# A two-dimensional convolution by generated filters: another way for the first filters to reach their partitions

## The edit

Channel 0's first filter no longer goes by DRAM. TensorE makes its row on all 128 partitions (column 0 of the last weights, broadcast), VectorE multiplies it by the decay, and four DMAs (two from SyncE's queue, two from ScalarE's) copy windows from partitions 0, 4, 8 and 12 of `row0` to 32 partitions each. The other seven filters of the first turn are stored 16 times in DRAM, and each copy serves 8 partitions; the full table is still stored for the later turns. In the first pair the low filter product is moved behind the low x product, and each waits for its own part. The last warm-up has 16 products in place of 30.

```diff
-WARM_LAYER = (6, 8, 8, 30)
+WARM_LAYER = (6, 8, 8, 16)
+SOURCES = 4
+COPIES = 16
+COPY_PITCH = 50240
...
+        row0_bank = psy[:, 1, 0, 0, :]
+        def windows(source):
+            group = P // SOURCES
+            row = row0[4 * source:4 * source + 1, :]
+            src = bass.AP(row.tensor, row.offset + group * source, [row.ap[0], [1, group], [1, S]])
+            return t_stage[group * source:group * source + group, 0, 0, :], src
...
+            sp.dma_start(decay0[:, :], decay[0, :].partition_broadcast(P)).then_inc(tables_landed, 16)
...
+            sp.wait_ge(row0_ready, 2)
+            for source in range(SOURCES // 2):
+                dst, src = windows(source)
+                sp.dma_start(dst, src).then_inc(t_first_landed, 16)
             sp.wait_ge(rows_ready, 3)
+            for f in range(2):
+                rows = grow[C * f:C * f + TURN, :]
+                src = bass.AP(rows.tensor, rows.offset, [rows.ap[0], [0, COPIES], [1, GROW]])
+                dst = bass.AP(gfirst.tensor, f * TURN * GROW, [[GROW, TURN], [COPY_PITCH, COPIES], [1, GROW]])
+                sp.dma_start(dst, src).then_inc(first_rows_stored, 16)
             sp.dma_start(grev, grow[:, :]).then_inc(rows_stored, 16)
-            sp.wait_ge(rows_stored, 16)
-            first = bass.AP(grev.tensor, 0, [[1, P], [1, S]])
-            sp.dma_start(t_stage[:, 0, 0, :], first).then_inc(t_first_landed, 16)
-            second = bass.AP(grev.tensor, C * GROW, [[1, P], [1, S]])
-            sp.dma_start(t_stage[:, 0, 1, :], second).then_inc(t_landed[0], 16)
-            load_t(0, 1)
+            def load_first(c, f):
+                group = P // COPIES
+                src = bass.AP(gfirst.tensor, (f * TURN + c) * GROW, [[COPY_PITCH + group, COPIES], [1, group], [1, S]])
+                return sp.dma_start(t_stage[:, c, f, :], src)
+            sp.wait_ge(first_rows_stored, 32)
+            load_first(0, 1).then_inc(t_landed[0], 16)
+            for f in range(2):
+                load_first(1, f).then_inc(t_landed[1], 16)
             load_x(0, 4)
-            load_t(0, 2)
+            for f in range(2):
+                load_first(2, f).then_inc(t_landed[2], 16)
             load_side(0, 2)
             load_x(0, 5)
             load_side(0, 3)
-            load_t(0, 3)
+            for f in range(2):
+                load_first(3, f).then_inc(t_landed[3], 16)
...
+                    if l == LAYERS:
+                        pe.matmul(row0_bank[:, t], weights[l][halves[0], 0:1].broadcast_to([ORDER, P]),
+                                  hidden[halves[0], t], start=h == 0, stop=h == 1).then_inc(row0_product, 1)
...
-            def product(ps, hi, lo, raw, c, f):
+            def product(ps, hi, lo, raw, c, f, first=False):
                 pe.matmul(ps, hi, t_hi[:, c, f, :], start=True, stop=False)
+                pe.matmul(ps, lo, t_hi[:, c, f, :], start=False, stop=False)
+                if first:
+                    pe.wait_ge(first_split, 1)
                 pe.matmul(ps, hi, t_lo[:, c, f, :], start=False, stop=False)
-                pe.matmul(ps, lo, t_hi[:, c, f, :], start=False, stop=False)
+                if first:
+                    pe.wait_ge(first_raw, 1)
                 return pe.matmul(ps[:, 0:H], raw, t_raw[:, c, f, :], start=False, stop=True)
...
                 if first:
-                    pe.wait_ge(first_split, 1)
+                    pe.wait_ge(first_hi, 1)
...
-            act.wait_ge(t_first_landed, 16)
+            act.wait_ge(row0_ready, 2)
+            for source in range(SOURCES // 2, SOURCES):
+                dst, src = windows(source)
+                act.dma_start(dst, src).then_inc(t_first_landed, 16)
+            act.wait_ge(t_first_landed, 16 * SOURCES)
             nc.scalar.copy(t_hi[:, 0, 0, :], t_stage[:, 0, 0, :]).then_inc(first_hi, 1)
-            nc.scalar.copy(t_raw[:, 0, 0, :], t_stage[:, 0, 0, H:S]).then_inc(first_hi, 1)
+            nc.scalar.copy(t_raw[:, 0, 0, :], t_stage[:, 0, 0, H:S]).then_inc(first_raw, 1)
...
-            dve.wait_ge(tables_landed, 32)
+            dve.wait_ge(tables_landed, 48)
+            dve.wait_ge(row0_product, 2)
+            nc.vector.tensor_tensor(backwards(row0[:, 0:S]), row0_bank, decay0[:, :], ALU.mult).then_inc(row0_ready, 1)
...
-            dve.wait_ge(first_hi, 2)
+            dve.wait_ge(first_hi, 1)
```

More of the change, by code:

```diff
@@ L53, in build_program @@
     TURNED = [c for c in range(TURN) if KINDS[c] == "T"]
+    gfirst = nc.dram_tensor("first_filters_reversed", (COPIES, COPY_PITCH), F32, kind="Internal").ap()
     grev = nc.dram_tensor("filters_reversed", (P, GROW), F32, kind="Internal").ap()
@@ L77, in build_program @@
         grow = sb("grow", [P, GROW])
+        row0 = sb("row0", [P, GROW])
+        decay0 = sb("decay0", [P, S])
         idle = sb("idle", [P, 2 * S], mybir.dt.bfloat16)
@@ L108, in build_program @@
         rows_stored = sem("rows_stored")
+        first_rows_stored = sem("first_rows_stored")
+        row0_product = sem("row0_product")
+        row0_ready = sem("row0_ready")
         x_landed = [sem(f"x_landed{q}") for q in range(PAIRS)]
@@ L114, in build_program @@
         first_hi = sem("first_hi")
+        first_raw = sem("first_raw")
         first_split = sem("first_split")
@@ L247, in stage1 @@
                         mm = product(psz[:, s, a, jc, :], x_hi[:, s, a, j], x_lo[:, s, a, j],
-                                     x_raw[:, q, a, 1, j], c, 0)
+                                     x_raw[:, q, a, 1, j], c, 0, first and a == 0 and jc == 0)
                     mm.then_inc(z_product, 1)
@@ L300, in split_t @@
             def split_t(i, c):
-                act.wait_ge(t_landed[c % TURN], 16 * (i + c // TURN + 1))
+                act.wait_ge(t_landed[c % TURN], 16 * (i + c // TURN + (2 if c % TURN else 1)))
                 k = c % TURN
@@ L350, in _ @@
             nc.vector.memset(grow[:, S:GROW], 0.0).then_inc(rows_ready, 1)
+            nc.vector.memset(row0[:, S:GROW], 0.0).then_inc(row0_ready, 1)
             dve.wait_ge(nets_landed, 16)
```

## What the kernel has to compute

```python
def _implicit_filter(z, w1, b1, w2, b2, w3, b3, wo, freq, t, deltas):
    h = jnp.sin(freq * (z @ w1 + b1))
    h = jnp.sin(freq * (h @ w2 + b2))
    h = jnp.sin(freq * (h @ w3 + b3))
    h = h @ wo
    decay = jnp.exp(-t * jnp.abs(deltas))
    return h * decay
...
# x is (4, 64, 256, 256) f32, z is (1, 256, 33), ORDER = 64, L = 256
hx = _implicit_filter(z, Xw1, Xb1, Xw2, Xb2, Xw3, Xb3, Xwo, Xfreq, t, deltas)
hy = _implicit_filter(z, Yw1, Yb1, Yw2, Yb2, Yw3, Yb3, Ywo, Yfreq, t, deltas)
k = jnp.einsum('ijk,imk->ijmk', hx, hy)[0]
k = jnp.transpose(k, (2, 0, 1))
fft_size = 2 * L
k_f = jnp.fft.rfft2(k, s=(fft_size, fft_size)) / fft_size
u_f = jnp.fft.rfft2(x.astype(jnp.float32), s=(fft_size, fft_size))
y = jnp.fft.irfft2(u_f * k_f, s=(fft_size, fft_size))[..., :L, :L]
out = y + x * bias[:, None, None]
```

## The kernel as it stood

| what | value |
| --- | --- |
| time, median of 3 runs | 589.33 us (589.32 to 589.59) |
| the profiled execution's own time | 589.23 us |
| its span in the profile | 587.4 us |
| TensorE matmul (PE) busy | 579.9 us, 99% |
| VectorE (DVE) / ScalarE (ACT) busy | 474.6 us, 81% / 272.3 us, 46% |
| share of PE in the chain that ended last | 96% |
| DMA moved | 218.86 MB, mean 373 GB/s |
| granted TensorE clock, mean | 0.999 |

### One profiled run, no edit

The page is one execution under the profiler, slowest core; times in us unless marked ns, Lnnn a source line. Parts: engine busy times, 40 slices in busy tenths (PEclk is TensorE's granted clock), DMA queues, the critical chain, the costliest instruction groups (busy, mean ns, idle before and its releaser), DMA issues.

```text
span 587.4 us, 11738 instructions
## 1 busy us (share of the span) xinstructions
PE 579.9 (99%) x3800; PEld 520.4 (89%) x3801; DVE 474.6 (81%) x745; ACT 272.3 (46%) x521; POOL 0.2 (0%) x4
## 2 busy tenths in 40 slices
PE   7999999999999999999999999999999999999997
PEld 3799999999999999999999999999999999999996
DVE  5588888888888888888888888888888888888885
ACT  2354454454454454454454454454454454454441
POOL 0000000000000000000000000000000000000000
PEclk9999999999999999999999999999999999999999
DMA  6899999999999999999999999999999999999943
GB/s 241 240 389 416 417 416 416 403 389 393 402 365 408 382 389 382 395 389 387 384 400 374 392 388 393 380 391 393 383 394 384 398 384 380 391 385 386 402 162 143
DMA packets 73304, 218.86 MB, mean 373 GB/s; under 512 B 7376, under 2 KB 24016, under 8 KB 73296
## 3 DMA queue, kind: packets, MB, share of 16 engines
q1 hardware_dynamic: 73296, 218.76, 97.6%
HBM read 151.42 MB, written 67.31 MB: 372 GB/s over the span
## 4 chain that ended last, share of the span: by engine, by line
PE 96%; DVE 1%; DMA 1%; ACT 0%; issue 0%; DVEq 0%
PE psz L233 19%; PE psy L268 15%; PE psy L270 15%; PE psy L269 15%; PE psz L232 10%; PE psz L230 10%; PE psz L231 10%; DMA t_stage<-filters_reversed 1%; DMA nets<-networks 0%; DVE angle L359 0%; PE psz L224 0%; DMA filters_reversed<-grow 0%; DVE nearly L376 0%; DVE partly L371 0%; ACT hidden L298 0%; DVE whole L367 0%
## 5 line engine op out<-in xcount | busy, mean ns | idle before, releaser
L320 ACT CAST z_hi<-psz 128x512 fp32r<-128x512 f32 x256 | 150.2, 587 | 290.9 <-PE psz L233 290.9
L411 DVE TENSOR_TENSOR z_lo<-psz,z_hi 128x512 fp32r<-128x512 f32 x256 | 176.4, 690 | 82.9 <-ACT z_hi L320 82.9
L428 DVE SCALAR_TENSOR_TENSOR y_out<-x_side,bias_bc,psy 128x512 f32<-128x512 f32 x256 | 190.1, 743 | 14.6 <-PE psy L270 0.5
L233 PE MATMUL psz<-t_raw,x_raw 128*128 128x128 f32 x1024 | 196.7, 273 | 0.0
L230 PE MATMUL psz<-t_hi,x_hi 128*128 128x256 f32 x512 | 175.5, 343 | 0.5 <-DVE t_lo L436 0.5
L268 PE MATMUL psy<-z_hi,t_hi 128*128 128x512 f32 x384 | 162.2, 422 | 0.0
L233 PEld LDWEIGHTS psz<-t_raw,x_raw 128*128 128x128 f32 x1024 | 158.9, 191 | 0.0
L270 PE MATMUL psy<-z_lo,t_hi 128*128 128x512 f32 x384 | 150.7, 392 | 0.0
L269 PE MATMUL psy<-z_hi,t_lo 128*128 128x512 f32 x384 | 149.9, 390 | 0.0
L232 PE MATMUL psz<-t_hi,x_lo 128*128 128x256 f32 x512 | 144.9, 283 | 0.0
L231 PE MATMUL psz<-t_lo,x_hi 128*128 128x256 f32 x512 | 144.1, 282 | 0.0
(11 more groups left out here) (27 smaller groups left out, 39.7 us busy)
## 6 DMA issues: line engine op xcount, KB each, us to landing
x_raw<-x_dram SPq DMA_DIRECT2D x128, 512.0 KB, 8.2
x_side<-x_turned_dram SPq DMA_DIRECT2D x128, 512.0 KB, 9.1
out_dram<-y_out SPq DMA_DIRECT2D x128, 512.0 KB, 7.4
t_stage<-filters_reversed SPq DMA_DIRECT2D x63, 256.0 KB, 8.7
nets<-networks SPq DMA_DIRECT2D x1, 258.0 KB, 2.8
t_stage<-filters_reversed SPq DMA_DIRECT2D x2, 128.0 KB, 4.0
filters_reversed<-grow SPq DMA_DIRECT2D x1, 192.0 KB, 2.0
decay_sb<-decay SPq DMA_DIRECT2D x1, 128.0 KB, 2.6
```

Source lines behind the costliest of these rows:

```text
L233: return pe.matmul(ps[:, 0:H], raw, t_raw[:, c, f, :], start=False, stop=True)
L320: nc.scalar.copy(z_hi[:, s, :, a, :], psz[:, s, a, :, :]).then_inc(z_hi_done, 1)
L411: nc.vector.tensor_tensor(z_lo[:, s, :, a, :], psz[:, s, a, :, :], z_hi[:, s, :, a, :].bitcast(F32), ALU.subtract).then_inc(z_lo_done, 1)
L428: nc.vector.scalar_tensor_tensor(out=y_out[:, q, a, :, :], in0=x_side[:, side_slot(q), a, :, :], scalar=scale, in1=psy[:, s, a, :, :], op0 ...
```

## Timing with the edit

Run time went up by 1.4%.

The changed kernel takes 597.77 us, median of 5 runs (596.87 to 598.97), against 589.37 us (589.32 to 589.64): ratio 1.0141, 95% interval 1.013 to 1.0152. It is 8.4 us slower. The forecast was 587.2 us, with 586.0 to 588.6.

A forecast was written before the change was run, and what follows sets the result against it. TensorE was taken to bound the kernel, so time follows its steady start: the second pair at 21.2 us in place of 23.28 gains 2.1 us, 589.3 - 2.1 = 587.2 us, range 586.0 to 588.6.

The forecast's parts named there:

- What bounds the kernel: Whole kernel: TensorE, busy 99% of the span once the first product runs; time moves with the start of steady work.
- The stores: Start-up, channel 0's second filter: two windows, two stores and the table issued at 0.4 us each, rows stored at 17.8 us.
- The clock in the gap: Start-up: TensorE's clock might fall in a new gap of 1.4 us; part of the slower case, 590.2 us.
- My slower case: Start-up: late loads of channels 1 and 2, or a clock drop, lose some 3 us: 590.2 us; chance of slower 0.07.
- The first product 3.5 us earlier: Start-up: first product starts at about 17.4 us, when the shorter warm-up ends, in place of 20.98 us.
- the end of the row pass: Start-up: extra row product and one VectorE pass over 128x256 (0.43 us) end at about 14.3 us.
- the wait for channel 0's second filter: After the first pair's stage one (19.7 us): filter copied and split at 21.2 us, cutting the gain to 2.1 us.
- The spread loads: Load of channel 0's second filter from spread addresses: 2.5 us in place of 3.4; if 3.4 stays, gain 1.2 us.

The follow-up runs named there:

- the last experiment: Changed kernel with the source partitions of its two 16-fold stores 4 apart in place of four neighbours: 593.06 us, ratio 1.0057 to the kernel before.

## Afterwards

### Why the prediction was wrong

**The main cause.** The change took the kernel from 589.37 to 597.77 us because channel 0's second filter came late. The two stores that write channel 0 to 3's rows to 16 places each read the same 4 neighbouring SBUF partitions 16 times. These partitions gave 26 GB/s in all, 17 to 18 packets of 1.5 KB in a microsecond, at 0.22 us a packet, where the old store of the full table, from 128 partitions, took 0.066 us a packet. So the rows landed 9.4 us after the first issue (17.23 to 26.62 us) and not 2.1 us. Without the 16 places the kernel took 590.64 us and not 597.77: 7.1 of the 8.4 us go with them and with the gap that they make, though some 0.7 us of that may be scatter of the start-up. With only the source partitions changed, to four that lie 4 apart (so that other channels' rows arrive), it took 593.06 us, 4.7 us less, and packets took 0.065 us.

**The sum, from the two traces.** The second pair of images starts 6.98 us later (30.26 against 23.28). That is 2.95 us for a later first store (17.23 against 14.28), and 7.33 us for its longer way (9.39 against 2.06); 2.38 us less from there to the low part of the second filter (2.98 against 5.36), and 0.92 us less from there to the second pair (0.66 against 1.58). The second pair's stage 1 then takes 1.48 us more (3.79 against 2.31). Together 8.46 us, and the span grew by 8.5: all of the loss lies before 34 us, and nothing is gained or lost behind.

**What bounds the kernel: right.** I said that the time moves with the start of the steady TensorE work. It does, to 0.1 us.

**The stores: wrong, and the step that turned the sign.** I took 2.05 us for each store from the old table's, and gave the two new ones until 17.8 us. The row that I borrowed has as many bytes as both new stores together (192 KB), but from 128 partitions; these come from 4 at a time. The page could not show that, but the diff did: a zero step of 16 over a source of 4 partitions. Which of its two consequences counts was not evident. The outermost dimension of 4 does put the work on about 4 of the 16 engines, by the DMA share of 0.23 while only the stores run. The Trainium skill, page DMA: Bandwidth & Descriptors, section Why a DMA increments its semaphore by 16 and not by 1, has the number of engines as the largest divisor, up to 16, of both outermost dimensions. By that rule it is 4 engines here, and the trace agrees with its share of 0.23. But that is not most of it. With the same rows stored one at a time the busy share was 0.79, and 27 GB/s moved against 26, with median packets of 0.66 to 0.78 us; the rows landed 7.9 us after the first issue in place of 9.4, and the kernel took 596.22 us. What counts most is the source: partitions 0, 32, 64 and 96 gave twice the packets (34 in a microsecond; 593.51 us, one run), and packets from 0, 4, 8 and 12 took the table's time (593.06 us), both with the outermost dimension of 4. The Trainium skill, page SBUF — State Buffer, section Door 1: The DMA port swizzle, has 16 ports of 8 partitions each, with 0 to 3 and 32 to 35 on one and 64 to 67 and 96 to 99 on another. By that table neighbours reach one port, 32 apart two, and 4 apart four. The traces agree: 17 to 18 packets in a microsecond from one port, 34 from two, and packets as short as the table's from four, where no limit of the source shows. They agree with its 27.2 GB/s for a port too, beside 26 GB/s here. The table's store beside the 16-fold ones costs little: with it moved behind, the stores still took 8.32 us.

**The clock in the gap: named, but too small.** My slower case had the clock falling in a gap of 1.4 us, and the load late, for 590.2 us. The gap became 7.59 us, and behind it the granted clock was 0.57 from 30 to 34 us. With idle products in the gap the clock stayed at 1.00, and the second pair's stage 1 took 2.34 us in place of 3.79: 1.45 us of the loss.

**The first product 3.5 us earlier: it came 1.03 us earlier.** I put the end of the row pass at 14.3 us; it was 15.7. One part is two products of 128 columns of weights, 0.4 us each in the trace, which I had held for nothing. Another 0.7 us is the clock in the start-up, which rose later in this profile than in those of four other runs with the same start-up code (the row pass at 15.24 us, against 14.5 us). The trace's record of the granted clock begins with the full level, at 9.6 us here and at 5.4 to 6.6 us in those four. Then the windows took longer: each of SyncE's two issues took 0.64 to 0.81 us in place of 0.4, and the copy started 3.7 us after the first issue in place of 2.5. The warm-up of 16 products was therefore over 0.9 us before the first product.

**This gain was never on the path.** Even 3.5 us would have been lost in the wait for channel 0's second filter. I saw this wait, but had the filter ready at 21.2 us; it was ready at 30.0 us, and this wait decides the design: the second filter's rows became available later, since the row, its decay pass and two window issues stand ahead of them in VectorE's and SyncE's order. The first store was issued at 17.23 us; it was 14.28 us before. With the first row still inside SBUF, but no 16 places, the kernel took 590.64 us, 1.3 us more than before, with the second pair 0.4 us later (23.69 us), and a second short wait at 28.98 us. There the store took 3.05 us, so that a quick store alone does not make the early first row pay; whether a quick store together with the quick spread loads would was not tried.

**The spread loads: right in length, small in worth.** I hoped for 2.5 us in place of 3.41; it was 2.52 us, and 2.49 to 2.70 us in the other runs. But the 3.41 us were the first filter's. With the 16 places taken away, the load of the second filter itself took 3.06 us, so that spreading saves 0.5 us on it, and cost 7.3 us to prepare.

**What stays open.** With the partitions 4 apart, packets were as short as the table's, yet the last store landed 4.2 us after its issue, and the first 16-fold issue to the landing was 5.0 us, against 2.05 us for the table before and 3.05 us for the table behind the window copies. The window copies ahead in the queues may take one microsecond of that. And here the number of engines may count: 128 packets of 0.065 us on 4 engines take at least 2.1 us (an estimate), where the table's 128 packets, on all of them, began within 0.7 us. No run took this apart.

### What to carry to other kernels

Price a DMA by the partitions that it reads or writes, not by its bytes: a store's duration from a row over 128 partitions says nothing of a store of the same bytes that reads 4 neighbours over and over. Before a small table is fanned out to several places, look which partitions its rows lie on: the median packet took 0.22 us from 4 neighbours, 0.12 us from sources 32 apart and 0.065 us from sources 4 apart, and with the last the kernel took 4.7 us less than with neighbours. Whether reading the rows from many partitions at once pays was not tried. And before a first item is hurried, follow the second: here the time was set by the second filter, and all that was put ahead of it in the issuing order made it later.

### What the runs showed of the hardware

- A read of 4 neighbouring partitions gave 26 to 27 GB/s with 0.23 of the DMA engines busy and with 0.79 of them busy: with more engines the median packet was longer, 0.22 us against 0.66 to 0.78 us. Over both groups of rows, from partitions 0 to 3 and 64 to 67, the landing came 1.5 us sooner with more engines.
- TensorE's clock in the start-up is not the same in each run. With the same start-up code, the first hidden layers were done in time for a row pass at 14.5 us in four profiles and at 15.2 to 15.5 us in three. The trace's record of the granted clock begins with the full level at 5.4 to 6.6 us in the four and at 9.5 to 10.1 us in the three. In the slower ones the products of the second warm-up took longer: six took 2.74 us in place of 1.85 us in the profile of before (first line: the changed kernel; second: before). This is 0.7 to 1.0 us of scatter; the changed kernel's runs spread over 2.1 us (596.87 to 598.97), while the runs of the kernel before spread over 0.3 us when taken beside it, and over 1.2 us beside the last experiment (588.93 to 590.1).

```profile
...
4.64 2.74 PE L249 MATMUL psy<-idle 128*128 128x512 bf16 x6
...
```

```profile
...
4.62 1.85 PE L211 MATMUL psy<-idle 128*128 128x512 bf16 x6
...
```
